# First sequence's local scores from fp32 queries and masked fp32 keys, and a new order of all engine queues

**Profiler page.** The page is one execution under the profiler, slowest core; times in us unless marked ns, Lnnn a source line. Parts: engine busy times, 40 slices in busy tenths (PEclk is TensorE's granted clock), DMA queues, the critical chain, the costliest instruction groups (busy, mean ns, idle before and its releaser), DMA issues.

```text
span 308.0 us, 7026 instructions; the slowest of 8 cores (303.0 to 308.0 us)
## 1 busy us (share of the span) xinstructions
PE 239.4 (78%) x2766; PEld 187.9 (61%) x2766; DVE 231.5 (75%) x475; ACT 214.1 (70%) x317; POOL 131.3 (43%) x172
## 2 busy tenths in 40 slices
PE   0042578778869999987699896999983799999985
PEld 0022454645445778765377785787963587889874
DVE  2599997987997578579969874999996935987211
ACT  0239885784324743269688895999998989999901
POOL 2039019549202840447883751864407090325000
PEclk9999975799996999999969997999997879999999
DMA  6999995015610424544100071450000081000000
GB/s 163 310 330 320 243 245 173 2 33 106 157 52 0 101 37 139 138 139 107 36 0 2 2 227 48 141 139 0 2 3 0 7 244 45 2 2 20 2 19 17
DMA packets 33157, 28.91 MB, mean 94 GB/s; under 512 B 1476, under 2 KB 30692, under 8 KB 32484
## 3 DMA queue, kind: packets, MB, share of 16 engines
q1 hardware_dynamic: 33124, 28.46, 33.2%
HBM read 19.48 MB, written 8.91 MB: 92 GB/s over the span
## 4 chain that ended last, share of the span: by engine, by line
PE 48%; DVE 22%; ACT 8%; DMA 8%; issue 6%; POOL 4%; SPq 1%; DVEq 0%; ACTq 0%; POOLq 0%
PE pu L2207 11%; PE pav L2207 7%; DMA k_st<-scr 3%; PE pm L2228 3%; DMA scr<-parts 3%; DVE zmin L685 3%; DMA x<-in_x_own 3%; DVE nmax L705 2%; ACT prob L1548 2%; PE pu L1970 2%; PE pav L2013 2%; PE pu L2013 2%; PE pav L1986 2%; DVE pst L575 2%; DVE zs L908 2%
## 5 line engine op out<-in xcount | busy, mean ns | idle before, releaser
L685 DVE TENSOR_REDUCE zmin<-zc 128x8 f32<-128x1024 f32 (+1 forms) x20 | 23.8, 1212 | 0.3
L1287 POOL TENSOR_TENSOR zs<-zc,zs 128x1024 f32<-128x1024 f32 x7 | 16.6, 2367 | 16.6 <-ACT zc L1607 16.6
L2207 PE MATMUL pu<-hid,h1t 128*128 128x256 f32 x96 | 22.7, 383 | 0.5 <-DVEq L926 0.4
L1606 ACT ACTIVATE zs<-zc 128x1024 f32<-128x1024 f32 x20 | 20.9, 1046 | 0.1
L705 DVE TENSOR_REDUCE nmax<-pu 128x4 f32<-128x768 f32 (+1 forms) x18 | 17.5, 993 | 4.6 <-PE pu L1902 4.6
L1292 POOL TENSOR_TENSOR zs<-zs 128x1024 f32<-128x1024 f32 x7 | 14.2, 2046 | 15.6 <-ACT zs L1649 15.6
L1607 ACT ACTIVATE zc<-zc 128x1024 f32<-128x1024 f32 x20 | 20.8, 1042 | 0.0
L1649 ACT ACTIVATE zs<-zs 128x1024 f32<-128x1024 f32 x20 | 20.5, 1045 | 0.0
L1548 ACT ACTIVATE prob<-pu 128x1024 f32<-128x1024 f32 x17 | 16.9, 1026 | 4.5 <-PE pu L1970 4.5
L2207 PEld LDWEIGHTS pu<-hid,h1t 128*128 128x128 f32 x96 | 17.5, 190 | 3.5 <-DVEq L926 0.7
L2054 PE MATMUL pm<-pack_early,xn 128*128 128x128 f32 x16 | 3.8, 325 | 18.8 <-POOL xf L1226 16.7
(11 more groups left out here) (313 smaller groups left out, 762.7 us busy)
## 6 DMA issues: line engine op xcount, KB each, us to landing
scr<-parts SPq DMA_DIRECT2D x16, 192.0 KB, 2.6
scr<-parts SPq DMA_DIRECT2D x8, 384.0 KB, 3.3
zc<-in_x_all SPq DMA_DIRECT2D x2, 1024.0 KB, 13.2
zs<-in_x_all SPq DMA_DIRECT2D x2, 1024.0 KB, 16.2
scr<-parts SPq DMA_DIRECT2D x16, 128.0 KB, 3.1
q_st<-scr SPq DMA_DIRECT2D x8, 256.0 KB, 5.0
k_st<-scr SPq DMA_DIRECT2D x8, 256.0 KB, 5.7
q_st<-scr SPq DMA_DIRECT2D x4, 512.0 KB, 4.9
```

Source lines behind the costliest of these rows:

```text
L685: V.tensor_reduce(out=dst, in_=src, axis=AX_X, op=ALU.min).then_inc(min_taken.sem, 1)
L1287: G.tensor_tensor(zs[:, c], zc[:, c], zs[:, c], ALU.add).then_inc(sum_done[n], 1)
L1606: S.activation(low, z, ACT.Sqrt, bias=(MIN_COSH - 1.0) / 2, scale=0.5)
L2207: last = PE.matmul(u.ap[:, c * T:(c + 1) * T], w[:, k, c * P:(c + 1) * P], src[:, k, :], start=(k == 0), stop=(k == HC - 1))
```

**Starting point.**

| what | us |
|---|---|
| time, median of 3 (lowest to highest) | 308.49 (308.38 to 308.66) |
| span of the profiled execution, slowest core | 308.0 (cores 303.0 to 308.0) |
| TensorE busy | 239.4 (78%) |
| VectorE busy | 231.5 (75%) |
| ScalarE busy | 214.1 (70%) |
| GpSimd busy | 131.3 (43%) |
| chain that ended last | TensorE 48%, VectorE 22%, ScalarE 8%, DMA 8%, issue 6%, GpSimd 4% |

**Reference program.**

```python
xn = layernorm(x)                                  # x: 32 x 256 x 128, 16 heads of 8
x = x + L0_attn(xn) + L0_ffn(xn)
xn = layernorm(x)
x = x + L1_attn(xn) + L1_ffn(xn)

# L0_attn: local part, window 128, on blocks of 128 queries
scores = einsum("bhnqd,bhnkd->bhnqk", qb, kb) * scale
scores = where((dist > 0) & (dist <= w) & (k_gpos >= 0), scores, NEG)
local = einsum(softmax(scores), vb)
# remote part: 64 pooled latent tokens, 4 heads; gate = sigmoid(local @ gl + remote @ gr)
# return (gate * local + (1 - gate) * remote) @ out_w + out_b

# L0_ffn: x scaled by gamma = max|xn| over ALL tokens, ternary weights
# L1_attn: hyperbolic distances of 16 heads, causal softmax, spike mask
# L1_ffn: w3(gelu(h2(gelu(h1(silu(w1 x) * (w2 x))))))
```

**Modification.** For sequence 0 only, layer 0, no parts are made, written or read back. ScalarE writes the fp32 queries of all heads as projected (`q_wide`), and VectorE writes the fp32 keys four times over, each copy with the other heads of every quarter of 32 rows set to zero (`k_wide`, 128 x 4 x 256). A matmul on one quarter then gives the scores of up to four heads. The maxima of sequence 0 keep their sign and are subtracted by a selection matmul (`sel`, -1) on their bf16 high and low parts. The heads of sequence 0 lie in another order in PSUM and in `prob0` (`WIDE_PLACE`). Sequences 1 to 3 are computed as before. The loads of SyncE's queue, the queues of all other engines and BANK_USES are in a new order throughout; some operations move between engines. The diff, cut to its core:

```diff
+QUARTER = P // 4
...
+LAST_MAXIMA = (4, 5, 5, 2)
...
-    "early": [("ident", P), ("w_qkv0", 3 * D), ("gam_col", 1), ("bet_col", 1), ("b_qk0", 2), ("b_v0", D), ("gate_l", HD)],
+    "early": [("ident", P), ("octets", 4), ("w_qkv0", 3 * D), ("gam_col", 1), ("bet_col", 1), ("b_qk0", 2), ("b_v0", D), ("gate_l", HD)],
...
+    c["octets"] = (np.arange(P)[:, None] % QUARTER // HD == np.arange(4)[None, :]).astype(np.float32)
...
+        q_wide, k_wide = u_qk[:, 0, :], hid1[:]
...
+        def wide_head(n, b, p):
+            if n >= 4:
+                return 8 * (n - 4) + 4 * b + p
+            return 4 * (2 * (n % 2) + b) + 2 * (n // 2) + p
+
+        WIDE_PLACE = {wide_head(n, b, p): 4 * n + 2 * b + p for n in range(4) for b in range(2) for p in range(2)}
+        quarter = lambda h: slice(QUARTER * (h // 4), QUARTER * (h // 4 + 1))
...
             load("early")
+            load_chunk(0)
+            load_chunk(1)
             load("first")
             load_x()
-            load_chunk(0)
-            load_chunk(1)
             load_chunk(2)
             load_chunk(3)
+            load_deep(1)
+            load("first_bf")
+            shift_ones()
+            load("rest_bf")
+            load_deep(0)
+            load_scales()
             load("rest")
+            write_parts(0, 1)
+            load_ternary()
+            unstack(0, 1)
             load("near")
-            load_scales()
-            load("first_bf")
-            load_ternary()
-            write_parts(0, 0)
-            load_deep(1)
-            unstack(0, 0)
-            shift_ones()
-            load_deep(0)
-            write_parts(0, 1)
-            stack_maxima(0, 0)
-            stack_maxima(0, 1)
-            unstack(0, 1)
             write_parts(0, 2)
-            load("rest_bf")
             stack_maxima(1, 0)
             stack_maxima(1, 1)
             unstack(0, 2)
...
+            def wide_keys():
+                u = use("qk", 0)
+                dve.wait_ge(q_wide_ready, 1)
+                V.scalar_tensor_tensor(k_wide, bc(u.ap[:, T:2 * T].unsqueeze(1), [P, 4, T]), b_qk0[:, 1:2], bc(octets.unsqueeze(2), [P, 4, T]),
+                                       ALU.add, ALU.mult).then_inc(u.free, 1)
...
-                V.tensor_reduce(out=dst, in_=src, axis=AX_X, op=ALU.max, negate=True).then_inc(u.free, 1)
+                if s == 0:
+
+                    by_place = nmax[0][:, 1].rearrange("p (v e j s) -> p v e j s", v=2, e=2, j=2)
+                    dst = nmax[0][:, 0, h:h + 8].rearrange("p (e s) -> p e s", e=2) if n < 2 else by_place[:, n % 2, :, n // 2 - 1, :]
+                V.tensor_reduce(out=dst, in_=src, axis=AX_X, op=ALU.max, negate=(s > 0)).then_inc(u.free, 1)
 
...
+            chunk_moments(0)
+            chunk_scales(0)
+            constants()
+            chunk_moments(1)
             latent_gates()
             moments0()
-            constants()
+            chunk_scales(1)
             scales()
+            half_normed(3)
             scales_again()
             normed(0)
-            chunk_moments(0)
-            chunk_moments(1)
-            chunk_scales(0)
-            chunk_scales(1)
-            normed(2)
             chunk_moments(2)
             chunk_moments(3)
+            half_most(0)
+            normed(2)
             chunk_scales(2)
-            half_normed(3)
+            wide_keys()
+            pool_tokens(0)
             half_normed(5)
-            ternary_magnitudes()
-            pool_tokens(0)
-            half_most(0)
-            layer1_weights()
-            last_weights()
             chunk_scales(3)
-            half_normed(4)
+            window_maxima(0, 0)
+            window_maxima(0, 1)
             latent_projections(0)
+            window_maxima(0, 5)
+            window_maxima(0, 3)
             half_most(1)
-            deep_weights(1)
-            half_most(2)
-            half_most(3)
-            window_maxima(0, 0)
-            window_maxima(0, 5)
+            values0(0)
             window_maxima(0, 2)
             window_maxima(0, 4)
...
             def operands0(s):
                 u = use("qk", s)
-                if s:
+                if s > 1:
                     act.wait_ge(parts_ready[0][s - 1], 1)
                 u.wait_full(act)
+                if s == 0:
+                    S.activation(q_wide, u.ap[:, 0:T], ACT.Identity, bias=b_qk0[:, 0:1]).then_inc(q_wide_ready, 1)
+                    return
...
+            def wide_scores(u, n):
+
+                columns = lambda b, count: u.ap[:, b * BANK:b * BANK + count]
+                if n < 2:
+                    for b in range(2):
+                        rows = quarter(8 * n + 4 * b)
+                        PE.matmul(columns(b, 4 * P).rearrange("p (h k) -> p h k", k=P), q_wide[rows, 0:P], k_wide[rows, :, 0:P], start=True, stop=False)
+                    masked(u, win0, lambda bank: bank.rearrange("p (h k) -> p h k", k=P), rows=(n, n))
+                    return
+                for a in range(2):
+                    for b in range(2):
+                        h = wide_head(n - 2, b, 0)
+                        rows, first = quarter(h), h % 4
+                        PE.matmul(columns(b, 2 * SPAN)[halves[a]].rearrange("p (h k) -> p h k", k=SPAN), q_wide[rows, P + a * QW:P + (a + 1) * QW],
+                                  k_wide[rows, first:first + 2, a * QW:a * QW + SPAN], start=True, stop=False)
+                masked(u, win1, lambda bank: bank[:, 0:2 * SPAN].rearrange("p (h k) -> p h k", k=SPAN), ends, rows=(n % 2, n % 2))
+
+            def wide_scores_by_key(u, n, per, keys, queries):
+
+                width = BANK // per
+                place = lambda b, p: u.ap[:, b * BANK + p * width:b * BANK + (p + 1) * width]
+                for p in range(per):
+                    for b in range(2):
+                        h = wide_head(n, b, p)
+                        PE.matmul(place(b, p), k_wide[quarter(h), h % 4, keys], q_wide[quarter(h), queries], start=(p == 0), stop=False)
+                for b in range(2):
+                    for p in range(per):
+                        last = PE.matmul(place(b, p), sel[:, wide_head(n, b, p), :], m_t[0][:, queries], start=False, stop=(p == per - 1))
+                last.then_inc(u.full, 1)
...
             def scores_by_key(s, n):
 
                 if n == EXP_ORDER[0]:
-                    pe.wait_ge(m_stacked.sem, m_stacked.at(s))
+                    if s == 0:
+                        use("mT", 0).wait_drained(pe)
+                        pe.wait_ge(pack_in["rest_bf"], 16)
+                    else:
+                        pe.wait_ge(m_stacked.sem, m_stacked.at(s - 1))
                 u = use(f"exp{n}", s)
                 u.wait_free(pe)
                 per, keys, queries = (2, slice(0, P), slice(0, T)) if n < 4 else (4, slice(P, T), slice(P, T))
+                if s == 0:
+                    wide_scores_by_key(u, n, per, keys, queries)
+                    return
                 width = BANK // per
...
-                    ready = 1 + max(EXP_ORDER.index(n) for n in (2 * v, 2 * v + 1, 4 + v))
+                    units = (2 * v, 2 * v + 1, 4 + v) if s else (v, 2 + v, 4 + v)
+                    ready = 1 + max(EXP_ORDER.index(n) for n in units)
...
-                            added(g, 0, h, prob0[:, h * T:(h + 1) * T], slice(0, T), first=(e == 0))
+                            at = h if s else WIDE_PLACE[h]
+                            added(g, 0, h, prob0[:, at * T:(at + 1) * T], slice(0, T), first=(e == 0))
...
+            half_t(0)
             input_t(0)
             project0(0)
-            half_t(0)
             half_t(1)
-            project_latent(0)
             half_t(2)
             input_t(1)
+            window_scores(0, 0)
+            window_scores(0, 3)
+            window_scores(0, 1)
+            project_latent(0)
+            project0(1)
+            window_scores(0, 5)
+            window_scores(0, 4)
+            project_values0(0)
+            window_scores(0, 2)
             half_t(3)
-            project0(1)
+            maxima_t(0, 0)
             latent_scores(0)
             half_t(4)
-            window_scores(0, 0)
-            window_scores(0, 5)
-            window_scores(0, 2)
-            project_values0(0)
-            window_scores(0, 4)
-            window_scores(0, 3)
-            window_scores(0, 1)
+            input_t(2)
             half_t(5)
-            maxima_t(0, 0)
-            input_t(2)
             half_t(6)
+            scores_by_key(0, 5)
+            scores_by_key(0, 2)
             half_t(7)
+            latent_weights_t(0)
+            scores_by_key(0, 1)
+            project0(2)
+            window_scores(1, 0)
+            window_scores(1, 1)
```

More of the change, by code:

```diff
@@ L280, in build @@
         xn1 = sb("xn1", [P, BLK, D])
+        hid1, hid2, hid3 = (sb(n, [P, HC, T]) for n in ("hid1", "hid2", "hid3"))
         emb = sb("emb", [P, BLK, 2 * D])
@@ L440, in unstack @@
```

(371 more changed lines are left out.)

302 lines of the change are left out of this document (143 added, 159 removed), and 36 rows, old and new, of the table BANK_USES.

**Outcome.** The edit cost 8.1% of the run time.

The changed kernel takes 334.19 us (median; before 308.66 in the same comparison), a ratio of 1.0813 with a 95% interval of 1.0763 to 1.0863. It was forecast at 300.5 us. The slowest core of its profiled execution has a span of 332.1 us, the quickest 321.4. Times are medians of all runs and ratios are of the fast runs alone (in the slow ones a die shows a lower clock and a longer span); by the fast runs alone the gaps of 25.5, 6.2 and 4.7 us named further on are 25.4, 6.1 and 4.3 us.

What follows compares the result with a forecast made beforehand. Where the change acts, the kernel was taken to wait for data, not an engine. VectorE wins 9 us, less 1.2 for the new operation: 308.5 - 8 = 300.5 us, range 295.5 to 307.

Steps and rivals of the forecast that it cites:

- the transfers to DRAM and back: Sequence 0's split queries and keys: 8.04 us write, 9.30 us restack before first window scores; removal starts these some 19 us earlier.
- the later landing of the input `x`: Input loads: two 1 MB chunks now go ahead of x, costing 4 to 5 us by the early transfer rates.
- the fp32 matmuls of 32 rows: Sequence 0's scores on TensorE: 14,300 columns at 1.25 ns make 18 us against bf16's 7, so 11 us more.
- matmuls on different row groups overlapping: Sequence 0's fp32 scores on TensorE: if they overlap, the extra cost is about none instead of 11 us.
- TensorE is idle for 33 of the first 50 us, so it fits there.: Early stretch on TensorE: the extra 11 us of fp32 scores fit into its idle time.
- the work of VectorE stay as it is: VectorE's work stays; at most 19.5 us idle in the first 100; 9 us won, less 1.2 for the new operation.
- The strongest way to the other side: Slower case, 310 us: fp32 scores don't overlap, meet preprocessing transposes, 11 us more TensorE at lower clock; slower overall 0.14.
- a worse order downstream: Part of the 310 us case: after the scores, it and the later x eat the rest of the gain; no separate size.

**Why the forecast of a faster kernel was wrong.**

The forecast was 300.5 us against 308.5, and the kernel takes 334.19 against 308.66. The main cause of the loss is that in the new order VectorE stands still behind GpSimd. VectorE's small SBUF instructions start while a long GpSimd instruction is open and end only when it, or a whole row of them, has ended. VectorE's busy time rose from 231.5 to 264.3 us with one instruction more. With GpSimd's masks, cosh sums and squared logs cut to a few columns (a part of the computation is left out) and their time put back as semaphore increments, the changed kernel took 307.31 us and the kernel before, treated alike, 302.64: a gap of 4.7 us where the uncut kernels differ by 25.5. With the cut alone the gap was 6.2 us. So 19 to 21 of the 25.5 us hang on those open instructions. Part of this may come by way of TensorE's clock, which was granted 0.91 from 100 to 280 us in the changed kernel and 0.98 with the cut and the increments; the runs don't separate the two. The 4.7 to 6.2 us that are left are about what the new scoring costs by itself in the old order (6.5 us).

Step by step:

- The forecast took the transfers to DRAM and back to be on the path of sequence 0, and expected its first window scores at 27 to 29 us instead of 47.7 without them. The direction was right, the size not: they begin at 33.6 us. For the later landing of the input `x` the forecast had 4 to 5 us. It landed 5.6 us later (15.7 us against 10.1), and behind VectorE's preprocessing, which now goes first, the normed input began 7.0 us later; the masked keys were ready at 31.7 us. The last 1.9 us are the transposes of sequence 1, which stand ahead in TensorE's queue and wait until 32.7 us for GpSimd.
- The forecast priced the fp32 matmuls of 32 rows at 1.25 ns a column, with no overlap. A row of the profile lists each fp32 matmul as two instructions (with these operands in bf16 the kernel has 2770 instead of 2822 for its 52 score matmuls), so the row of 0.72 us and x4 that this price was taken from held two matmuls of 144 columns, not four, and it should have been read as 2.5 ns. Measured at full clock, a unit of 2 x 512 columns took 1.13 us and one of 4 x 256 columns 1.13 us: 1.1 ns a column. That the two errors nearly cancelled was luck. Two fp32 matmuls of 96 rows and 256 columns took 1.13 us as well, at half the columns, which points to matmuls on different row groups overlapping, the case that the forecast had only beside its sum; no run tested it. What the sum lacked is the selection matmuls, 0.61 us a unit, six of them. The scoring alone, in the old order, added 11.8 us to TensorE's busy time, and the forecast had 11.
- "TensorE is idle for 33 of the first 50 us, so it fits there." This failed. The scores stand in a row, the maxima and all that follows wait for them, and on six of the eight cores TensorE was granted 0.50 from 35 to 50 us, after a stretch of fp32 transposes and projections. The slowest core had its last maximum at 54.1 us against 55.1 before; a core that was granted 0.97 in that stretch had it at 45.7. But this is not the main loss: the six cores ended at 323.2 to 332.1 us and the two with the higher clock at 321.4 and 328.5, and the kernel with the cut GpSimd instructions and the increments took 307.31 us with 0.50 to 0.51 in that stretch on all eight. Idle time summed over a stretch isn't idle time at the place where the work must stand. The new scoring in the old order of all queues took 315.09 us, a ratio of 1.0207 (1.015 to 1.0263): by itself it cost 6.5 us, and the 1.7 us by which its first scores came earlier did not reach the end.
- The forecast let the work of VectorE stay as it is, gave it 9 of its 19.5 idle us back, and so came to 308.5 - 8 = 300.5 us. This is the step that failed most: what VectorE has to do stayed, but the time for it grew by 32.8 us, and the forecast had no term for that. A 128x64 `tensor_scalar` that takes 0.20 us was open for 5.93 us behind nine GpSimd masks in a row, a 128x32 one 2.33 us behind a cosh sum. The chain of waits passes through such instructions between 150 and 235 us, where eight of them run over by some 17 us together. There the changed kernel loses its ground: on the quickest core, with 0.97 early on, the second layer's input statistics came at 121.1 us for sequence 1 (119.1 to 122.6 on the cores of the kernel before), but at 175.7 for sequence 2 (166.9 to 170.6) and 232.4 for sequence 3 (214.9 to 220.2).
- The strongest way to the other side was put at 310 us: the fp32 scores at a lower clock, with the later `x` and "a worse order downstream" eating the rest. The lower clock is in the trace, but it was not the strongest. The worse order was named, yet without a mechanism or a price of its own: a change that reorders all queues can move two engines' instructions onto each other. In the kernel before there was a hint: its VectorE had only about 8 us of such overruns beside 131 us of GpSimd's work, so its order kept the two apart, and a new order need not.

Keeping sequence 0's operands in bf16 instead of fp32, with the new order, took 338.42 us and left VectorE's busy time at 264.6 us. So the loss is not in the main a matter of the fp32 operands. That run had 0.57 from 35 to 50 us on its slowest core and 0.81 near its end (against 1.00), so what the fp32 operands and the early half clock cost by themselves stays open.

The stalls follow what the Trainium skill says in "SBUF — State Buffer", section "Who interferes with whom": VectorE's second pair of SBUF ports is GpSimd's only one, and whichever instruction starts first holds it while the other blocks; `tensor_scalar` and copies can be liable to it, and so are instructions with two SBUF inputs while GpSimd's instruction reads SBUF; `tensor_reduce` is not. The traces agree in which instructions stall: of 44.4 us of overrun in the changed kernel 17.6 are on `tensor_tensor` with all operands in SBUF and 20.4 on `tensor_scalar` in SBUF, but only 1.0 on all reductions (SBUF and PSUM together) and 1.2 on `tensor_tensor` and `scalar_tensor_tensor` with a PSUM operand. By the page the winner holds the ports "for the whole instruction"; here one VectorE instruction waited across nine GpSimd instructions, 5.93 us.

**What to carry to other kernels.**

When a change reorders the queues of VectorE and GpSimd, list for the new order which VectorE instructions with only SBUF operands can start inside a long GpSimd instruction; each can cost the rest of it, and a tiny one on a chain of waits costs as much as a large one. A busy time that grows with the same instructions is the sign: compare the mean ns of the same shape in both profiles before looking for dependencies. And before work is called hidden in idle time, look at whether it stands in one row on its engine with everything else waiting for it.

**What was not expected of the hardware.**

- A VectorE instruction that starts inside a GpSimd one isn't let in between GpSimd's next ones when they follow without a gap: 5.93 us across nine masks of 0.63 to 1.08 us, the same on three cores (5.92 to 5.93 us), at this one place of the program. Rows of 6 to 24 semaphore increments on GpSimd, 0.078 us apart and 574 in all, did not hold VectorE: its 93 instructions that were open beside them ran over by 2.4 us together.
- TensorE was granted 0.50 from 35 to 50 us on six cores and 0.97 to 1.00 on the other two, with the same program; the slowest core of the profiled execution is among the six. In the 15 us ahead, TensorE was busy 8.9 to 10.0 us on the six and 9.2 and 10.0 us on the two, so what decided it does not show.
